# Feed-forward loop: order of the first and second products on TensorE

### What does this kernel compute?

```python
x = x + _layernorm(attn(_layernorm(x), Wq, bq, ..., Wo, bo))
x = x + _layernorm(ffn(_layernorm(x), w1, conv_w, conv_b, w2))

def ffn(x, w1, conv_w, conv_b, w2):         # D_MODEL 1024, D_HIDDEN 4096
    h = bit_linear(x, w1)                   # x quantised to 8 bit per token, w1 ternary
    h = depthwise_conv1d(h, conv_w, conv_b) # 3 taps along the tokens
    h = silu(h)
    return bit_linear(h, w2)                # h quantised to 8 bit per token, w2 ternary
```

### What does the change do?

In each step of the loop TensorE made `first_product(2p)`, `second_product(2q)`, `first_product(2p+1)`, `second_product(2q+1)`. Now it makes both first products, then both second products. Where `q % 16 == 0` this was the order before as well. At the chunk's end, the transposes of `cmx` and the matmuls of `diag` now stand after `second_product(2q)`, which was ahead of `first_product(2p+1)` before. Nothing else changes.

```diff
@@ tensor_program, the loop over p
                 q = p - LP
                 if p < NP:
                     first_product(2 * p)
+                    first_product(2 * p + 1)
                 if 4 <= p < 20:
                     if p == 4:
                         t.wait_ge(s_c33, 1)
@@
                     t.wait_ge(s_corr, 1)
                 if q >= 0 and q % 16 != 0:
                     second_product(2 * q)
-                if p < NP:
-                    first_product(2 * p + 1)
                 m, at = divmod(p, 16)
                 if at == 3 and 1 <= m <= NCH:
                     t.wait_ge(s_cm, m)
```

### What did one profiled run look like?

How to read it: one execution, slowest core, us unless ns; L and a number is a source line. 1 busy time by engine, 2 the same in 40 slices (tenths; PEclk the granted TensorE clock), 3 DMA queues, 4 the chain that set the end, 5 groups by cost and what they waited for, 6 DMA issues and landing times.

```text
span 3323.6 us, 47794 instructions; the slowest of 8 cores (3301.4 to 3323.6 us)
## 1 busy us (share of the span) xinstructions
PE 2825.8 (85%) x15788; PEld 1487.8 (45%) x15788; DVE 1872.0 (56%) x3273; ACT 1460.5 (44%) x2089; POOL 562.6 (17%) x618
## 2 busy tenths in 40 slices
PE   3999999997799898989898884527999999999997
PEld 1455555553344343434343432214655555555553
DVE  3445888853432524334342525238888788878872
ACT  3663333331421423233332323124666776767665
POOL 0111222210000000000000000001233343434335
PEclk9999999998899999999998996759999999999999
DMA  8772444411401222223241304960021111112101
GB/s 208 242 232 84 149 165 159 146 39 59 150 26 45 42 50 40 58 32 64 27 72 42 52 13 54 135 71 9 9 68 34 35 42 60 35 35 64 38 27 51
DMA packets 139460, 246.01 MB, mean 74 GB/s; under 512 B 62032, under 2 KB 88656, under 8 KB 137168
## 3 DMA queue, kind: packets, MB, share of 16 engines
q1 hardware_dynamic: 131664, 217.77, 27.2%
q0 software_dynamic: 7552, 25.18, 1.9%
HBM read 175.79 MB, written 67.13 MB: 73 GB/s over the span
## 4 chain that ended last, share of the span: by engine, by line
PE 63%; DVE 14%; ACT 7%; issue 7%; DMA 5%; SPq 3%; POOL 1%; DVEq 1%; ACTq 0%; POOLq 0%
PE pr L644 13%; PE ph L695 10%; PE pk L563 10%; PE pv L563 10%; PE po L666 6%; PE po2a L714 5%; PE po2b L714 5%; DMA xqt<-xqs 2%; DVE mx L1304 1%; DVE ph L1260 1%; PE pkv L612 1%; DVE cmx L1311 1%; ACT ot L850 1%; DVE xr L1160 1%; ACT ot L857 1%
## 5 line engine op out<-in xcount | busy, mean ns | idle before, releaser
L695 PE MATMUL ph<-xqT,w1q_s 128*128 128x258 bf16 x4096 | 552.8, 278 | 61.6 <-DVE Y L1269 39.7
L695 PEld LDWEIGHTS ph<-xqT,w1q_s 128*128 128x128 fp8e4 x4096 | 396.4, 99 | 251.4 <-issue 120.9
L926 ACT ACTIVATE ph<-hb,cbcol,w1col 128x256 f32<-128x256 f32 x512 | 290.1, 567 | 364.7 <-DVE hb L1255 364.2
L294 POOL TENSOR_TENSOR st<-st,cst 128x1 f32<-128x1 f32 x96 | 80.6, 839 | 1749.3 <-DVE st L288 1736.6
L714 PE MATMUL po2a<-w2q_s,hq 128*128 128x512 fp8e4 x1024 | 309.0, 384 | 0.8 <-ACT hq L959 0.8
L714 PE MATMUL po2b<-w2q_s,hq 128*128 128x512 fp8e4 x1024 | 309.5, 384 | 0.0
L529 POOL TENSOR_TENSOR Y<-Y,sc2B 128x512 f32<-128x512 f32 x256 | 287.9, 1157 | 77.4 <-ACT sc2B L979 77.2
L1269 DVE SCALAR_TENSOR_TENSOR Y<-hb,w2col,ph 128x256 f32<-128x256 f32 x512 | 246.8, 482 | 72.2 <-DVE ph L1260 42.9
L1255 DVE TENSOR_TENSOR hb<-ph,invB 128x258 f32<-128x258 f32 x512 | 216.2, 422 | 108.4 <-PE ph L695 105.4
L1147 DVE TENSOR_TENSOR ot<-po,boB 128x512 f32<-128x512 f32 x64 | 42.7, 688 | 394.4 <-PE po L666 392.7
L1260 DVE SCALAR_TENSOR_TENSOR ph<-hb,w0col,ph 128x256 f32<-128x256 f32 x512 | 245.4, 479 | 17.9 <-ACT ph L926 17.7
(11 more groups left out here) (195 smaller groups left out, 4668.8 us busy)
## 6 DMA issues: line engine op xcount, KB each, us to landing
qstage<-w1t SPq DMA_DIRECT2D x16, 2048.0 KB, 10.7
qstage<-w2t SPq DMA_DIRECT2D x16, 2048.0 KB, 10.7
xin<-x SPq DMA_DIRECT2D x32, 512.0 KB, 11.5
xr<-x SPq DMA_DIRECT2D x32, 512.0 KB, 6.3
x<-xr SPq DMA_DIRECT2D x32, 512.0 KB, 10.4
x2in<-x SPq DMA_DIRECT2D x16, 1024.0 KB, 4.9
out<-x2in SPq DMA_DIRECT2D x32, 512.0 KB, 6.1
xqT<-xqt SPq DMA_DIRECT2D x16, 516.0 KB, 4.9
```

What stands on the lines that cost most here:

```text
L695: mm = t.matmul(out=ph[g % 3][:, 0:258], lhsT=w1q[:, c, s * 128:(s + 1) * 128], rhs=xqT[:, k % 2, c, :], start=(c == 0), stop=(c == 7))
L926: a.activation(out=ph[g % 3][:, 0:256], in_=hb[:, g % 4, 1:257], func=AF.Identity, bias=cbcol[:, s:s + 1], scale=wcol[1][:, s:s + 1]).then ...
```

### How long did it take before?

| what | before |
|---|---|
| median of 3 runs | 3321.18 us (3320.03 to 3327.8) |
| the profiled execution's own time | 3325.16 us |
| its span, slowest core | 3323.6 us |
| TensorE busy, share of the span | 2825.8 us, 85% |
| VectorE busy | 1872.0 us, 56% |
| ScalarE busy | 1460.5 us, 44% |
| GpSimd busy | 562.6 us, 17% |
| from 2500 to 2750 us: TensorE, VectorE, ScalarE busy | 232.74, 202.19, 174.13 of 250 us |
| granted TensorE clock there | 0.99 of full speed |

### What was predicted before the run?

The prediction took TensorE to bound the loop, 7.04 us per two pairs, with VectorE close behind at 6.81 us. A gain of 6 us and a loss of 6 us summed to about zero: 3321 us, range 3306 to 3338 us.

### Did it help?

New time over old: 0.9929, so faster.

The changed kernel is faster by 0.7%: the ratio to the kernel before is 0.9929, with a 95% interval of 0.9903 to 0.9954, or about 24 us of 3321 us. Of its four executions two took 3297.51 and 3299.03 us; in the other two (3377.67 and 3451.6 us, which make the median of all four 3338.35 us) the cores of one die ran at a lower clock, and the ratio leaves them out.

The account below looks back on a forecast made before the run.

Parts of the forecast that it names:

- The pair takes 3.52 us and TensorE bounds it: In the changed loop, first and second product together hold TensorE 1.76 us, a pair 3.52 us; the change removes no work.
- The chunk's maximum comes 0.36 us earlier, a gain of 6 us: At the chunk's end, VectorE is through at 4.03 instead of 4.39 us; 16 times 0.36 us gained.
- The odd first product needs its buffer earlier, a loss of 6 us: Product two pairs on, wanted at 7.93 us, VectorE through at 8.04; some 0.06 us average over about 108 double pairs.
- The wait on the accumulators stays: TensorE's 17.1 us of waits on the accumulators over 750 us were taken as untouched by the change.
- Faster: Outcome of the whole kernel being faster by over 0.3%, given a chance of 0.23.
- The strongest way to another side: Behind a chunk's end, two first products find one buffer free; over a microsecond more per chunk, 16 us, giving 3340 us.

### Why was the prediction wrong?

The forecast was no change, 3321 us within 3306 to 3338 us; measured were 3297.51 and 3299.03 us, a ratio of 0.9929 (0.9903 to 0.9954). The cause of the gain, in parts: TensorE ran at half clock for less time (10.3 us); the order itself, by shorter waits of TensorE from the second chunk on, gave 10.2 us at the same clock; and the first chunk ended sooner (4.9 us, 69.2 to 64.3 us). Together 25.4 us up to the sixteenth chunk's maximum, less 1.7 us more behind it, against 24 us by the ratio. The forecast had the clock and the first chunk at nothing, and a gain and a loss of 6 us each where the loss did not come.

- **The pair takes 3.52 us and TensorE bounds it.** Right: 3.51 us after. No work became cheaper.
- **The chunk's maximum comes 0.36 us earlier, a gain of 6 us.** Right in kind. TensorE's waits for it fell from 31.9 to 24.1 us, 0.49 us each of 16. But this wait by itself is no measure of the gain. With the new order in only the pair that completes the maximum, it fell to 19.9 us and the time did not change (ratio 1.0001, 0.9960 to 1.0041): 5.3 us came back as waits for a free PSUM buffer and 3.5 us as half clock.
- **The odd first product needs its buffer earlier, a loss of 6 us.** It did not come, and this is the step of the sum itself that failed. Waits for a buffer got more numerous and shorter behind the first chunk (44 of 19.1 us in sum before, 67 of 18.5 us after, on core 1). The estimate took the steady pattern to its limit, but in each chunk two other waits set TensorE back, and VectorE catches up in them (read from the waits, not tried alone).
- **The wait on the accumulators stays.** It fell from 20.0 to 16.7 us on 14 chunks of core 1, 1.4 to 1.2 us each. It ends when ScalarE has emptied the accumulators, and ScalarE gets to that after the centre tap of the pair before. That tap belongs to an odd slice, which is now made earlier (read from the timelines, not tried alone). By the medians of the eight cores, from the first to the sixteenth maximum, the waits for the maximum fell from 30.7 to 22.9 us and those on the accumulators from 20.0 to 16.7 us, and those for a buffer stayed (28.3 and 28.6 us). That is near the 10.2 us which the order is worth at the same clock.
- **The first chunk was not looked at.** The sum dealt only with the loop in which first and second products alternate. But the diff moves the odd first product ahead of the column-sum matmuls too, in a part where VectorE, not TensorE, sets the pace. With the new order in the first chunk alone, the stretch to the first maximum fell from 69.2 to 64.1 us; the next fifteen chunks took 965.0 us as against 966.1 us, with as much lost at half clock as before (13.7 us).
- **The clock was taken as given, and that is the step that failed most.** The sum has no term for it: it counts every product at its full-speed length. The granted clock over the 250 us read was 0.99 (0.986 before rounding), and what is missing there is 3.4 us, two stretches at half clock. In windows of 2 us the clock is 1.00 with stretches of 3.4 us at 0.50, each behind an idle gap of TensorE: in the kernel before nearly always the one of 2.0 to 2.4 us ahead of the maximum's transposes (62 of 65 on eight cores), in the changed one always the one of 1.2 to 1.3 us ahead of a new chunk's accumulators (18 of 18). Each costs about 1.7 us. Across the cores of the changed kernel this is seen without any experiment: from the first to the sixteenth chunk's maximum the one with no such stretch needed 942 us, the two with four 949 to 950 us. With both gaps shortened to 0.4 and 0.6 us by added matmuls, no such stretch was left from the second chunk's maximum to the sixteenth, and the old order took 952.4 us from the first to the sixteenth instead of 966.1 us, although TensorE had more to do. The new order with its gaps filled took 942.2 us instead of 945.6 us. "TensorE: Matmul & The Clock Gate" of the Trainium skill, in "HAM oscillation — how this bites in real kernels", puts the price of such time at its length times (1 - 1.2/2.4). The trace agrees: 3.4 us at half clock, 1.7 us lost.
- **Chances.** "Faster" had 0.23. The strongest way to another side was given as a slower kernel, by waits of over a microsecond more per chunk in the catch-up behind a chunk's end. Waits for a buffer are there, but the old order had as many us of them. (Its sum, 16 us and the loss of 6 us on top of 3321 us, gives 3343 us and not the 3340 us stated.)

My first theory after the result was wrong too: that the shorter gap ahead of the maximum did it all. Filling that gap alone (waits 6.5 instead of 31.9 us) changed neither time (1.0005, 0.9962 to 1.0047) nor clock (13.6 us lost). The eight stretches at half clock of core 1 only moved from behind that gap to behind the one at the accumulators.

What stays open: why the new order has 0 to 4 such stretches per core where the old one has 7 to 9. Both gaps are shorter with it (about 1.5 for 2.0 us at the maximum, and 1.2 for 1.4 us at the accumulators).

The kernels with 1.4 us at the accumulators all had many, whatever the gap at the maximum: 7 to 9 with 2.0 us there, 10 or 11 with 1.1 us (the new order in one pair only), 7 or 8 with 0.4 us (that gap filled). The kernels with 1.2 us there had few: 0 to 4 with 1.5 us at the maximum, 0 to 3 with 1.8 us (all pairs but one reordered). So the 0.2 us less at the accumulators may matter more than the larger cut at the maximum. But in the kernels with few the chunks also follow each other at another pace (63.0 to 63.5 us for 64.4 us), and no run separates the two.

The 10.2 us of the order at the same clock are measured as a whole; their split among the waits is read from the traces only. The split between clock and order holds to about 2 us: by what filled gaps gave back the clock is worth 10.3 us, by the record of the granted clock 12.0 us (18.8 us lost before, 6.8 us after).

### What carries over to other kernels?

When a loop is bound by TensorE, read the granted clock in windows of a few microseconds and not as an average: here a mean of 0.99 hid as much as the schedule change was worth, and filling one of two idle gaps only passed the slow stretches on to the other. Compare schedules with all gaps filled by throwaway matmuls to split the clock from the order. And where two engines are nearly balanced, do not take one wait as the sum: here one fell by 12 us and gave nothing, while the order that makes both slices for the following engines first shortened two waits in every chunk and gained 10.2 us.

### What did the runs show of the hardware?

Idle gaps of only 1.2 to 2.4 us between dense matmuls were followed by 3.4 us at half clock, but not each time: 7 to 9 times per core before and 0 to 4 after, between the second and the sixteenth chunk's maximum, and different from core to core with the same program. A longer gap was not always the one that did it: in the changed kernel all 18 stretches came behind the gaps of 1.2 to 1.3 us and none behind those of 1.4 to 1.7 us. "TensorE: Matmul & The Clock Gate" of the Trainium skill, in "HAM oscillation — how this bites in real kernels", names gaps of more than about 3.4 us as those to avoid; here shorter ones did it, and the measurement decides. Matmuls without use, 7 or 4 of 512 columns in a gap, cost nothing (7 in the one gap: ratio 1.0005), and in both gaps they held the clock: with about 160 matmuls more, the old order ran 13.7 us faster from the first to the sixteenth chunk's maximum.
